# One ring of seven PSUM banks for exponents, rows of maxima, maxima and turns

### Which function is being tuned?

```python
xn = layernorm(x)
q, k, v = split(clip(xn @ w_qkv.T, -8, 8)); q = ln(q); k = ln(k)
scores = q @ k.T * HEAD_DIM ** -0.5 + slopes * (pos_k - pos_q)      # causal
s = (softmax(scores) @ v) @ w_out.T
g = silu(xn @ W.T + bias + lora(xn))
out = x + s * g
```

### What was edited?

All seven banks but that of the values' product form one ring of single banks. Every use of a bank in a quad has a place in it, in the order in which TensorE writes them; before a write TensorE waits for whoever read the place seven before, VectorE or ScalarE. An exponential that read a pair of banks in one instruction becomes two instructions of one bank each. The maxima before the loop use six banks in place of three, and the four turns of the last projected tiles come after the first four of these slots. The turn of the second half's maxima comes one unit earlier (before unit 7, it was before unit 8), and the turns of the output weights take places of the ring in the last quad. Two banks change their numbers in the projections.

```diff
-        ering = [psum[:, 2 + 2 * i:4 + 2 * i, :] for i in range(ERING)]
-        rring = [bank[0], bank[1], bank[6]]
-        out_t = bank[7]
+        ring, out_t = bank[0:RING], bank[RING]
...
+RING = 7
+def places():
+    exp_at, rows_at, red_at, owner, n_exp = {}, {}, {}, {}, 0
+    at = 0
+    for u in range(NU):
+        for c in range(2):
+            if ROWS_U[c] == u:
+                rows_at[c], owner[at] = at, ("exp", n_exp)
+                at, n_exp = at + 1, n_exp + 1
+        for j in range(2):
+            if j < unit_pairs(u):
+                exp_at[u, j] = at
+                for g in range(2):
+                    owner[at] = ("exp", n_exp)
+                    at, n_exp = at + 1, n_exp + 1
+            for r in SPREAD[2 * u + j]:
+                red_at[r] = at
+                for g in range(2):
+                    owner[at] = ("red", 2 * r + g)
+                    at += 1
+    return exp_at, rows_at, red_at, owner, n_exp
...
-        turn_after = {0: 0, 1: 1, 3: 2, 5: 3}
+        turn_after = {0: 0, 1: 1, 2: 2, 3: 3}
+        HRING = RING - 1
...
+                def bank_free(n, left, at):
+                    back, of = at - RING, left
...
+                    kind, _ = OWNER[back]
+                    if kind == "exp":
+                        pe.wait_ge(exp_done, exp_base(before, of) + count(of, "exp", back) + 1)
+                    else:
+                        pe.wait_ge(red_done, 2 * red_base(before, of) + count(of, "red", back) + 1)
...
-                    def free(g):
-                        if not (isinstance(slot, int) and 2 * slot + g < RRING):
-                            pe.wait_ge(red_done, 2 * slot + g - RRING + 1)
...
-                    if not (left == FIRST and exp_base(n, left) + use < ERING):
-                        pe.wait_ge(exp_done, exp_base(n, left) + use - ERING + 1)
-                    for k, p in enumerate([j] if ns == 2 else range(2)):
+                    for k, p in enumerate([j] if np == 2 else range(2)):
                         for g in range(2):
+                            if k == 0:
+                                bank_free(n, left, at + g)
...
-                                if ns == 2:
-                                    act.activation(prob[u % NPROB][:, 2 * j:2 * j + 2, 0:w], src[:, :, 0:w], ACT.Exp).then_inc(exp_done, 1)
-                                else:
-                                    act.activation(prob[u % NPROB][:, :, 0:w].rearrange("r (p g) w -> r p g w", p=2),
-                                                   src[:, :, 0:2 * w].rearrange("r g (p w) -> r p g w", p=2), ACT.Exp).then_inc(exp_done, 1)
+                                for g in range(2):
+                                    src = ring[(EXP_AT[u, j] + g) % RING]
+                                    act.wait_ge(exp_out[g], unit_base(n, left) + pairs_before(left, u) + j + 1)
+                                    if np == 2:
+                                        act.activation(prob[u % NPROB][:, 2 * j + g, 0:w], src[:, 0:w], ACT.Exp).then_inc(exp_done, 1)
+                                    else:
+                                        act.activation(prob[u % NPROB][:, g:QH:2, 0:w], src[:, 0:2 * w].rearrange("r (p w) -> r p w", p=2),
+                                                       ACT.Exp).then_inc(exp_done, 1)
```

More of the change, by code:

```diff
@@ L81, in diag_before, with slot_at, slot_of_end, has_slot @@
     return sum(is_diag(x) for x in range(u))
[L85 to L90, removed]
+MAX = [[(0, 0, 0), (0, 4, 1), (1, 0, 0), (1, 4, 1)], [(0, 1, 0), (1, 1, 0)],
[3 rows of a table added]
+NMAX, END0, END1 = len(MAX), 5, len(MAX) - 1
 def piece_cols(qb, kc):
     return min(CW, P * (qb + 1) - CW * kc)
-R1, R0, TURN_R, NRED = N1 - LEAD, N1 - LEAD + N0, N1 + N0 - 1, N1 + N0 + 1
-HEAD_R = N0 + LEAD
-PRE_R = NRED - 1
+HEAD = 9
+TURN_R, NRED = 18, NMAX + 1
+FIRST, LAST = QUADS, 0
+def slot_at(r):
+    i = HEAD + r - (r > TURN_R)
+    return 1 + i // NMAX, i % NMAX
+def slot_of_end(end):
+    return next(r for r in range(NRED) if r != TURN_R and slot_at(r)[1] == end)
+def has_slot(left, r):
+    return r == TURN_R or slot_at(r)[0] <= left or left == LAST and r in WO_SLOTS
+def has_unit(left, u):
+    return left < FIRST if u < NU1 else left >= 1
 def spread():
@@ L120, in after_slot @@
 def after_slot(r):
-    return next(u for u in range(NU + 1) if u and SPREAD[2 * u - 1].stop > r)
-U_ROWS1 = after_slot(R1 + 2)
-U_ROWS0 = min(NU - 1, after_slot(R0 + 2))
+    return min(NU - 1, next((u for u in range(1, NU) if SPREAD[2 * u - 1].stop > r), NU - 1))
+ROWS_U = [after_slot(slot_of_end(end) + 2) for end in (END0, END1)]
+ROWS_Q = [slot_at(slot_of_end(end))[0] for end in (END0, END1)]
+assert ROWS_U[0] != ROWS_U[1]
+HEAD_ROWS = int(HEAD > END0)
 U_TAKE1 = NU1 - 1 + LAG
 U_TAKE0 = LAG - 1
-FULL_E = sum(unit_slots(u) for u in range(NU)) + 2
@@ L132 @@
[L132 to L135, removed]
+WO_SLOTS = (0, 1)
+RING = 7
[19 more added lines that the diff above has]
+    return exp_at, rows_at, red_at, owner, n_exp
@@ new lines, with has_rows, has_place @@
+EXP_AT, ROWS_AT, RED_AT, OWNER, FULL_E = places()
+PLACES = -(-len(OWNER) // RING) * RING
+FULL_X = FULL_E - 2
+def has_rows(left, c):
+    return ROWS_Q[c] <= left
+def has_place(left, at):
+    if at not in OWNER:
+        return False
+    kind, number = OWNER[at]
+    if kind == "red":
+        return has_slot(left, number // 2)
+    if at in ROWS_AT.values():
+        return has_rows(left, 0 if ROWS_AT[0] == at else 1)
+    return has_unit(left, max(u for (u, j), first in EXP_AT.items() if first <= at))
@@ L138, in red_base, with count, exp_base @@
+def count(left, kind, at=PLACES):
+    return sum(OWNER[x][0] == kind for x in range(at) if has_place(left, x))
+def exp_base(n, left):
+    if left == FIRST:
+        return HEAD_ROWS
+    if left == LAST:
+        return HEAD_ROWS + count(FIRST, "exp") + (QUADS - 2) * FULL_E + count(1, "exp") + FULL_E - count(2, "exp")
+    return n * FULL_E + HEAD_ROWS + count(FIRST, "exp")
 def red_base(n, left):
     if left == FIRST:
-        return HEAD_R
+        return HEAD
     if left == LAST:
-        return HEAD_R + PRE_R + (QUADS - 2) * NRED + R1 + 1
@@ L143, in red_base @@
[L143 to L171, removed]
@@ L174, in has_unit @@
[L174 to L189, removed]
+        return HEAD + (QUADS - 1) * NRED + count(1, "red") // 2
+    return (n + 1) * NRED + HEAD
@@ L190, in half_base, with unit_base, pairs_before @@
+def unit_base(n, left):
     if left == FIRST:
         return 0
[L192 to L207, removed]
+    return n * (FULL_X // 2) + sum(unit_pairs(u) for u in range(NU1, NU))
+def pairs_before(left, u):
+    return sum(unit_pairs(x) for x in range(u) if has_unit(left, x))
@@ L210, in build @@
+assert count(BUFS, "exp") == FULL_E == count(2, "exp") and count(2, "red") == 2 * NRED
+assert all(has_place(FIRST, at) for at in range(PLACES - 2 * RING, PLACES) if at in OWNER)
 def build(nc, x_in, w_qkv, q_w, q_b, k_w, k_b, w_out, lora_a, lora_b, ffn_w, ffn_bias, lora_w, alibi, out):
@@ L232, in build @@
         low = [sb(f"low_{t}", [1, S], F32) for t in "qk"]
-        turner = Turner(nc, sem, sb, [bank[2], bank[3]], ident, scratch)
+        turner = Turner(nc, sem, sb, [bank[6], bank[7]], ident, scratch)
         quad_in = QuadLoads(sem, scratch, alibi, alibi_r, ones, low)
@@ L252, in build @@
         wo_lo = qT[1][:, :, :].rearrange("p a (b d) -> p (a b) d", d=D)
-        attend_stage(nc, sem, psum, bank, turner, quad_in, qT, kT, v_all, ident, mask_q, mask_k, attn, w_out, wo_hi, wo_lo, stage)
+        attend_stage(nc, sem, bank, turner, quad_in, qT, kT, v_all, ident, mask_q, mask_k, attn, w_out, wo_hi, wo_lo, stage)
         combine_stage(nc, sem, bank, x_in, wo_hi, wo_lo, z_all, at, staged, stage, ident, out)
@@ L431, in project_stage @@
         turn_bank = [bank[0], bank[1]]
-        out_bank = bank[4:8]
-        prep_bank = [bank[2], bank[3]] + out_bank
+        out_bank = bank[2:6]
+        prep_bank = [bank[6], bank[7]] + out_bank
         xr = x_in.rearrange("b (t p) d -> (b t) p d", p=P)
@@ L759, in _, with attend_stage @@
                 groups(v, body)
-def attend_stage(nc, sem, psum, bank, turner, quad_in, qT, kT, v_all, ident, mask_q, mask_k, attn, w_out, wo_hi, wo_lo, stage):
+def attend_stage(nc, sem, bank, turner, quad_in, qT, kT, v_all, ident, mask_q, mask_k, attn, w_out, wo_hi, wo_lo, stage):
     with ExitStack() as ctx:
@@ L846, in _ @@
                     turner.sync(sp, *turner.last_pair(k))
-                sp.wait_ge(exp_done, 1)
-                send_rows(0, 0)
+                if HEAD_ROWS:
+                    sp.wait_ge(exp_done, 1)
+                    send_rows(0, 0)
                 quad_in.load(sp, 2, 2, qT[2], kT[2])
@@ L903, in _, with copy_rows @@
             def _(act):
-                def copy_rows(c, number, slot):
+                def copy_rows(c, number, src):
                     act.wait_ge(rows_out, number + 1)
```

(189 more changed lines are left out.)

55 lines of the change are left out of this document (18 added, 37 removed), and 3 rows, old and new, of the table MAX.

### What did one profiled run look like?

The page is one execution under the profiler, slowest core; times in us unless marked ns, Lnnn a source line. Parts: engine busy times, 40 slices in busy tenths (PEclk is TensorE's granted clock), DMA queues, the critical chain, the costliest instruction groups (busy, mean ns, idle before and its releaser), DMA issues. The chain is left out here.

```text
span 837.7 us, 16430 instructions
## 1 busy us (share of the span) xinstructions
PE 754.6 (90%) x5261; PEld 451.0 (54%) x5261; DVE 576.6 (69%) x1083; ACT 417.4 (50%) x586; POOL 152.6 (18%) x247
## 2 busy tenths in 40 slices
PE   2899999999968989989989889889989889889898
PEld 2688888888844444444444444444444444433686
DVE  1666666566567678778788777788688778751475
ACT  2213333333330556656566656656556566578332
POOL 3002112212230111211211212202112212211220
PEclk9899999999975699999999999999999999999899
DMA  9403233224739225625616625517517427000244
GB/s 293 160 26 118 96 102 125 88 90 130 163 91 197 66 34 65 97 34 64 89 30 72 80 39 72 76 31 84 72 24 95 62 36 96 3 2 1 88 163 150
DMA packets 44738, 71.24 MB, mean 85 GB/s; under 512 B 10372, under 2 KB 27988, under 8 KB 44652
## 3 DMA queue, kind: packets, MB, share of 16 engines
q1 hardware_dynamic: 44636, 67.60, 41.7%
q0 software_dynamic: 64, 3.15, 0.9%
HBM read 47.46 MB, written 24.12 MB: 85 GB/s over the span
## 5 line engine op out<-in xcount | busy, mean ns | idle before, releaser
L1125 DVE TENSOR_REDUCE top<-psum 128x1 f32<-128x512 f32 (+3 forms) x608 | 370.0, 657 | 93.2 <-PE psum L989 57.1
L938 ACT ACTIVATE prob<-psum 128x1024 f32<-128x1024 f32 (+1 forms) x256 | 244.8, 971 | 178.9 <-PE psum L1011 177.8
L989 PE MATMUL psum<-kT,qT 60*128 60x512 f32 (+3 forms) x768 | 200.2, 416 | 33.8 <-DVE top L1125 29.4
L1028 PE MATMUL psum<-prob,vq 128*32 128x512 f32 (+3 forms) x1536 | 169.0, 512 | 4.9 <-ACT oT L917 3.7
L1011 PE MATMUL psum<-qT,kT 63*128 63x512 f32 (+3 forms) x768 | 151.5, 411 | 12.1 <-ACT prob L938 9.7
L895 POOL TENSOR_SCALAR_AFFINE_SELECT prob<-prob 128x512 f32<-128x512 f32 x128 | 80.5, 634 | 440.5 <-ACT prob L938 213.2
L989 PEld LDWEIGHTS psum<-kT,qT 60*128 60x128 f32 x768 | 105.8, 196 | 94.0 <-DVE top L1125 73.7
L1011 PEld LDWEIGHTS psum<-qT,kT 63*128 63x128 f32 x768 | 73.3, 192 | 136.7 <-ACT prob L938 91.9
L975 PE MATMUL psum<-mask_k,mask_q 64*128 64x128 bf16 (+1 forms) x704 | 96.3, 275 | 6.7 <-DVE top L1125 4.6
L302 POOL TENSOR_TENSOR part<-full,part 128x512 fp32r<-128x512 f32 x32 | 41.2, 1289 | 190.8 <-ACT part L298 190.6
L615 PE MATMUL psum<-wt_hi,xT_hi 128*128 128x512 f32 x256 | 73.1, 407 | 1.3 <-DVE wt_lo L698 1.3
(11 more groups left out here) (89 smaller groups left out, 568.2 us busy)
## 6 DMA issues: line engine op xcount, KB each, us to landing
kT<-k_scratch SPq DMA_DIRECT2D x96, 128.0 KB
qT<-q_scratch SPq DMA_DIRECT2D x96, 128.0 KB
q_scratch<-part SPq DMA_DIRECT2D x32, 256.0 KB, 2.2
k_scratch<-part SPq DMA_DIRECT2D x32, 256.0 KB, 2.2
xt<-_attn_hidden_states_dram SPq DMA_DIRECT2D x16, 256.0 KB, 2.7
xc<-_attn_hidden_states_dram SPq DMA_DIRECT2D x16, 256.0 KB, 2.7
out_dram<-y SPq DMA_DIRECT2D x16, 256.0 KB, 2.0
kT<-alibi_scratch SPq DMA_DIRECT2D x32, 96.0 KB
```

The lines of the kernel that those rows point to most:

```text
L938: act.activation(prob[u % NPROB][:, 2 * j:2 * j + 2, 0:w], src[:, :, 0:w], ACT.Exp).then_inc(exp_done, 1)
L989: mm = pe.matmul(rring[banks[g]][:, x * w:(x + 1) * w], qT[s][rows, p, qb * P:(qb + 1) * P], kT[s][rows, p, kc * CW:kc * CW + w], start=no ...
L1028: mm = pe.matmul(out_t[32 * h:32 * h + 32, q0 - CW * c:q0 - CW * c + w], vq[s][:, kb, h, :], prob[u % NPROB][:, h, 0:w], start=(u == first ...
L1125: v.tensor_reduce(dst, src, AX.X, ALU.max).then_inc(red_done, 1)
```

### How long did it take before?

| | |
|---|---|
| time, median of three runs | 844.28 us |
| the profiled execution, its span | 839.49 us, 837.7 us |
| TensorE (PE) busy over the span | 754.6 us, 90% |
| VectorE (DVE) busy over the span | 576.6 us, 69% |
| ScalarE (ACT) busy over the span | 417.4 us, 50% |
| between 400 and 500 us: PE, DVE, ACT busy | 90.16, 78.82, 60.09 us |
| granted TensorE clock in that stretch | 0.98 |

### Did it help?

The edit cost 6.4% of the run time.

The changed kernel takes 898.26 us (median of four runs, 893.32 to 904.48) against 844.68 us (842.39 to 846.68): 1.0639 times as long, 95% interval 1.0561 to 1.0718. The profiled execution has a span of 899.2 us.

The account below looks back on a forecast made before the run. TensorE, busy nine tenths of the stretch, was taken to set the pace. 2.1 us gained less 0.4 charged, net 1.7 us over some 15 quads, is 25 us, head and tail about even: 820 us, between 803 and 846.

Parts of the forecast that it names:

- 60% of the waits for VectorE: TensorE's waits for VectorE, 2.0 us a quad; with the lost overlap 3.5 us, of which 60%, 2.1 us, was to go.
- the overlap that is lost: TensorE's paired maxima matmuls running singly after a held second one: five waits a quad, estimated at 1.5 us a quad.
- the split exponentials: On ScalarE, 0.17 us more 20 times a quad; still not the limit, but banks come back later: 0.4 us a quad charged.
- The way to a slower end: Shared order makes exponents wait for VectorE; a third of ScalarE's added 3.4 us a quad exposed: about 860 us; slower 0.18.

### Why was the prediction wrong?

**The main cause.** The forecast was 820 us, 25 us less than before; the change takes 54 us more, because SyncE now issues the load of a later quad's queries and keys after both sets of row sends, about 10 us later in the work, and TensorE then stands 6.2 us a quad before the first maxima slot that reads them. With that order alone put back, the changed kernel took 817.8 us in place of 898.26; with that order alone put into the kernel before, it went from 843.07 to 951.52 us. So the late load costs some 80 us, and the ring's own gain of 25 us takes part of that off. The new order came with the ring but has nothing to do with it: the two sends were gathered into one loop, sorted by the unit they follow, and the load, which had stood between them, was left behind it. SyncE issues in program order, so the load waited for a turn at unit 11, the last of a quad's twelve, though the exponentials of unit 7, which free its buffer, were done before: with the load put back SyncE's listed wait for them is 0.2 us in all between 300 and 720 us.

**The step that failed: the sum had no term for the transfers.** The prediction counted banks, reduces and exponentials and never asked when the next quad's data is issued, how long it takes to land and how much time is left. The trace of the kernel before had the rows: the load was issued at 499.16 us and its slot ran at 522.2 us, 23 us later. In that trace the transfer engines are busy with it until about 16 us after the issue, and in the two kernels with the late load TensorE went on 18.9 and 19.5 us after it. So some 4 to 7 us of slack stood against a shift of 10 us.

**The clock was not in the sum either.** After a wait for the load TensorE runs for some microseconds with a granted clock near the lower level, 1.2 GHz: 0.55 of 2.4 GHz in the 4 us after the wait that ended at 518.12 us, 1.00 in the 8 us after that. The Trainium skill ("TensorE: Matmul & The Clock Gate", Part 1: The HAM clock gate) says that the throttled state is the default and that activity releases it; the trace agrees, with 0.68 during the wait, 0.55 behind it and 1.00 once TensorE has worked again. Between the changed kernel and the one with the load put back, the same matmuls differ by 758.2 - 735.6 = 22.6 us of busy time; 60.5 us of idle time make up the rest of the 83.1 us between the two spans. How much of the 22.6 us is the clock alone was not separated.

**The ring gained twice what was forecast, and that its total came to 25 us is luck.** With the load put back, the kernel is 25.3 us faster than before, just the forecast's total. The forecast took off 60% of the waits for VectorE and of the overlap that is lost when a slot's second matmul is held and runs alone, 2.1 us a quad, and charged 0.4 us for the split exponentials: 1.7 us net. But from one of ScalarE's copies of an output to the same copy of the next quad it is 31.5 us in the kernel before and 27.9 us with the load put back, 3.6 us less. Two quads of each, cut at these copies, the second with the turn of the loop in it (us, then busy time of PE, PEld, DVE, ACT, POOL, granted clock, DMA share, GB/s), first the kernel before:

```profile
342.50:373.97 31.47, 28.41 (x248) 13.50 (x249) 25.21 (x48) 19.55 (x25) 5.59 (x10) 1.00 0.43 64
373.97:406.92 32.95, 29.90 (x248) 14.06 (x248) 25.25 (x48) 19.66 (x26) 6.44 (x11) 0.95 0.51 68
```

```profile
340.44:368.31 27.87, 27.60 (x248) 13.55 (x247) 24.55 (x48) 20.50 (x45) 5.58 (x10) 1.00 0.58 74
368.31:407.16 38.85, 29.36 (x248) 14.16 (x247) 24.54 (x48) 20.87 (x45) 5.66 (x10) 0.87 0.38 54
```

TensorE's idle time in the quad without the turn falls from 3.06 to 0.27 us, and its busy time from 28.41 to 27.60 us. Between 320 and 720 us it lists no wait for VectorE and none for the exponentials any more (25.5 and 7.6 us before). So nearly all waits went and not 60% of those for VectorE, while the lost overlap, estimated at 1.5 us, gave back 0.8. Over 13 quads 3.6 us are 47 us, and 22 us of that were kept (393.1 us for 415.1); the forecast had no term for what took the rest. One quad in three holds the turn of the loop (three quads a trip): TensorE stands there for 6 to 9 us, three times between 320 and 720 us, 24.5 us in all, and such a quad takes up to 39 us, where the kernel before takes 33. The entry into attention matters less: between 220 and 320 us TensorE waits 5.8 + 6.5 + 5.0 = 17.3 us for transfers, where it waited 2.6 + 0.9 = 3.5 us before, but the same copy of an output comes only 1.5 us later (321.11 us, before 319.60).

**The split exponentials cost about what was forecast, but not all of it where the forecast had it.** The forecast charged 0.4 us a quad, because their banks come back later. The split alone, in the kernel before, cost 6.9 us. In the two traces 13 quads of the loop take 418.4 us with it and 415.1 without, 0.26 us a quad, and TensorE's waits for the exponentials stay the same (8.2 and 7.6 us in 400); 5.8 of the 9.9 us between the two traced spans stand ahead of these quads. Through which wait the split costs is not shown.

**The way to a slower end was the wrong one.** It had exponents waiting for VectorE in the shared order and the added ScalarE work exposed, 860 us. The first is not seen: TensorE's only large waits in the changed kernel are for the load. The second is small: the added work, tried alone in the kernel before, cost 6.9 us and not the 17 us (15 quads) that a third of 3.4 us a quad would be.

### What carries over to other kernels?

When a change rewrites how one resource is shared, read what it does to the program order of every engine, the one that issues transfers above all: a load behind a wait that it does not need is as late as that wait. For each load keep three numbers at hand, issue, landing and first use; the slack here was a few microseconds, and a faster TensorE uses it up too (with the load put back the first use came 21.1 us after the issue, in the kernel before 23). Judge a restructuring only after such a side effect has been put back alone; here it hid a gain of 3%.

### What did the runs show that I had not expected?

With the load put back, TensorE stands once per trip of the loop (three quads), at the first matmul of the trip, where the trace names nothing it waits for. Two of the three places, in the timeline of that kernel:

```profile
381.99 0.90 PE L1060 MATMUL psum<-qT,kT 63*128 63x512 f32 x2 [9.14 <-issue]
...
476.69 0.91 PE L1060 MATMUL psum<-qT,kT 63*128 63x512 f32 x2 [9.20 <-issue]
```

The third, at 568.82 us, is 6.15 us long. In the changed kernel the same places show 2.5 to 2.7 us; in the kernel before no wait over 1 us stands there, though a quad with the turn takes 1.5 us longer than the others. The instruction queue moved this much between 300 and 820 us, first with the load put back, then in the kernel before (packets, MB, share of 16 engines):

```profile
q8 instruction: 40, 0.66, 0.7%
```

```profile
q8 instruction: 13, 0.21, 0.2%
```

In the changed kernel it was 38 packets, 0.62 MB.

A loop body of the ring thus seems to be fetched anew on every trip, and the fetch to take longer when a quad's load is in flight at that moment (from 371 to 383 us the transfer engines were three quarters busy). The Trainium skill ("Runtime: NRT & Kernel Launch", Instruction fetch mechanics) says that instructions come in blocks of 16 KiB and that a taken branch to a block that is not at hand stops the engine until it is fetched; 0.66 MB in 40 packets are 16.5 KB each, which agrees with the size; that TensorE's stop is such a fetch no run here shows. The cause of the 24.5 us was not tried and stays open.
